# A two-layer attention and network kernel: heads in 64-row halves of the array, one PSUM ring for each reader

## The edit

A head now has rows of its own: six products of 8 rows, then 2 rows of maxima, 50 rows in all, and the two heads of a pair lie at rows 0 and 64 of the stacks. `k_stack` holds each pair once. Score matmuls take 50 rows (48 for the maxima), and tiles and units are issued in pairs that lie in different row halves and write to different banks. The causal mask becomes two matmuls of 64 rows, one of 128 columns and one of 64.

`score_bank`, `max_bank` and `misc` are replaced by two rings: four banks for whatever ScalarE reads, three for whatever VectorE reads, in the order `ACT_ORDER` and `DVE_ORDER`. The values have 18 columns, so that two groups of heads accumulate in one `heads_bank`; the copy, the transpose and the division of heads come once for two groups. The units of layer 0 and its tiles are cut anew (12 units and 12 tiles in a group, before 11 and 11). The projection onto `drive` is computed in two column halves, and the loop over batches is written out.

```diff
-TERM_ROWS = 2 * HEAD_DIM
-MAX_ROW = len(Q_PARTS) * TERM_ROWS
-ROWS = MAX_ROW + 4
+HALF = P // 2
+MAX_ROW = len(Q_PARTS) * HEAD_DIM
+ROWS = MAX_ROW + 2
+V_COLS = 2 * (HEAD_DIM + 1)
...
 UNITS = {
-    0: (((0, (0, 2, 1, 3)), (1, (0, 1)), (1, (2, 3))), ((2, (0,)), (2, (1,)), (2, (2,))),
-        ((2, (3,)), (3, (0,)), (3, (1,))), ((3, (2,)), (3, (3,)))),
-    1: tuple(tuple((qb, (j,)) for j in range(GROUP)) for qb in range(BLOCKS)),
+    0: (((0, (1, 3)), (0, (0, 2)), (1, (1, 3)), (1, (0, 2))), ((2, (1,)), (2, (0,)), (2, (3,)), (2, (2,))),
+        ((3, (1,)), (3, (0,))), ((3, (3,)), (3, (2,)))),
+    1: tuple(((qb, (1,)), (qb, (0,)), (qb, (3,)), (qb, (2,))) for qb in range(BLOCKS)),
 }
...
-    0: (ONE_EACH, ONE_EACH, ((0, 1), (2, 3)), ((0, 1, 2, 3),)),
+    0: (ONE_EACH, ONE_EACH, BY_HALF, BY_HALF),
...
-SCORE_BANKS, MAX_BANKS = 3, 3
+ACT_BANKS, DVE_BANKS = 4, 3
...
-        k_stack = [sb(f"k_stack{n}", [P, PAIRS, 2, TOKENS], BF16) for n in range(2)]
-        v_ones = [sb(f"v_ones{n}", [P, BLOCKS, HEADS, HEAD_DIM + 1]) for n in range(2)]
+        k_stack = [sb(f"k_stack{n}", [P, PAIRS, TOKENS], BF16) for n in range(2)]
+        v_ones = [sb(f"v_ones{n}", [P, BLOCKS * COUPLES, 2, GROUP, V_COLS]) for n in range(2)]
...
+            def open_act(use):
+                wait(pe, act_read, ACT_AT[use] + 1 - ACT_BANKS)
+                return act_bank(use)
+            def open_dve(use):
+                wait(pe, dve_read, DVE_AT[use] + 1 - DVE_BANKS)
+                return dve_bank(use)
...
+            def score_tile(slot, t, k):
...
+                pair, lo = pair_of(group, j // 2), HALF * (j % 2)
+                return pe.matmul(bank_of(("E", slot, t))[:, k * width:(k + 1) * width],
+                                 k_stack[n][lo:lo + ROWS, pair, kb * P:(kb + 1) * P],
+                                 q_stack[n][lo:lo + ROWS, pair, first:TOKENS], start=True, stop=(l == 1))
...
+            def fill_pair(pair):
+                for k in range(2):
+                    for f in pair:
+                        if k < len(heads_of(f)):
+                            kind, slot, at = f
+                            last = (score_tile if kind == "E" else score_unit)(slot, at, k)
+                            if layer_of(slot) == 1:
+                                last.then_inc(act_full if kind == "E" else dve_full, 1)
+                    for narrow in (False, True):
+                        for f in pair:
+                            if layer_of(f[1]) == 0 and k < len(heads_of(f)):
+                                last = mask(f, k, narrow)
+                                if narrow and k == len(heads_of(f)) - 1:
+                                    last.then_inc(act_full if f[0] == "E" else dve_full, 1)
...
+            def times_v(slot):
...
+                pe.wait_ge(act_read, last_tile(slot) + 1)
...
+                if kb == 0 and gp == 0:
+                    pe.wait_ge(heads_free, group // 2 + 1)
+                for j in range(GROUP):
+                    begin, width = prob_at(l, kb, j)
+                    last = pe.matmul(heads_bank[32 * j:32 * j + V_COLS, first:TOKENS],
+                                     v_ones[n][:, kb * COUPLES + g2, gp, j, :],
+                                     probs[slot % P_RING][:, begin:begin + width], start=(kb == 0 and gp == 0),
+                                     stop=(kb == BLOCKS - 1 and gp == 1), skip_group_check=True, tile_position=(0, 32 * j))
+                last.then_inc(pv_done, 1)
...
+            for s in range(SLOTS):
+                for kind, what in order_of(s):
+                    if kind == "fill":
+                        fill_pair(what)
+                    elif kind == "pv":
+                        times_v(what)
+                    elif kind == "max":
+                        turn_max(what)
+                    elif kind == "heads":
+                        turn_heads(what)
+                    elif kind == "side":
+                        side(*what)
```

More of the change, by code:

```diff
@@ L99, in tiles_of, with pair_of @@
     return TILES[layer_of(slot)][slot % BLOCKS]
[L102 to L111, removed]
+def pair_of(group, jp):
+    return 2 * (group % GROUPS) + jp
 ALL_GROUPS = SLOTS // BLOCKS
@@ L135, with heads_of @@
[L135 to L141, removed]
+def heads_of(fill):
+    kind, slot, k = fill
+    return tiles_of(slot)[k] if kind == "E" else units_of(slot)[k][1]
@@ new lines, in half_of, with pairs_of @@
+def half_of(fill):
+    return heads_of(fill)[0] % 2
+def pairs_of(slot):
+    tiles = [("E", slot, t) for t in range(len(tiles_of(slot)))]
+    ahead = slot + LEAD
+    units = [("M", ahead, u) for u in range(len(units_of(ahead)))] if ahead < SLOTS else []
+    rounds = len(tiles) // 2
+    out = []
+    for k in range(rounds):
+        first, end = (2 * (len(units) // 2 * r // rounds) for r in (k, k + 1))
+        out += [tiles[2 * k]] + units[first:end] + [tiles[2 * k + 1]]
+    return [out[k:k + 2] for k in range(0, len(out), 2)]
@@ L167, with order_of @@
 SIDE_STEPS = side_steps()
-def early_misc(slot):
+def order_of(slot):
     group, at = divmod(slot, BLOCKS)
[L173 to L181, removed]
+    pairs = pairs_of(slot)
+    out = [(k / len(pairs), ("fill", pair)) for k, pair in enumerate(pairs)]
+    if slot > 0:
+        out.append((PV_AT, ("pv", slot - 1)))
+    if group > 0 and group % 2 == 0:
+        if at == int(TAKE_HEADS_AT):
+            out.append((TAKE_HEADS_AT % 1, ("take_heads", group // 2 - 1)))
+        if at == int(HEADS_AT):
+            out.append((HEADS_AT % 1, ("heads", group // 2 - 1)))
+    if at == int(MAX_AT) and group + 1 < ALL_GROUPS:
+        out.append((MAX_AT % 1, ("max", group + 1)))
+    out += [(f, ("side", step)) for f, step in SIDE_STEPS[slot]]
+    return [item for _, item in sorted(out, key=lambda x: x[0])]
@@ L192, with enter @@
[L192 to L196, removed]
+ACT_ORDER, DVE_ORDER = [], []
+def enter(kind, what):
+    if kind == "fill":
+        for f in what:
+            (ACT_ORDER if f[0] == "E" else DVE_ORDER).append(f)
+    elif kind == "max":
+        ACT_ORDER.append(("max", what))
+    elif kind == "heads":
+        DVE_ORDER.append(("heads", what))
+    elif kind == "side":
+        chain, step, n = what
+        if step in ACT_READS[chain]:
+            ACT_ORDER.append((chain, step, n))
+        elif step in DVE_READS[chain]:
+            DVE_ORDER.append((chain, step, n))
@@ new lines, with last_tile @@
+for _step in START:
+    enter("side", _step)
+for _s in range(LEAD):
+    enter("fill", [("M", _s, u) for u in range(len(units_of(_s)))])
+    if _s == BLOCKS:
+        enter("max", 0)
+for _s in range(SLOTS):
+    for _kind, _what in order_of(_s):
+        enter(_kind, _what)
+enter("heads", ALL_GROUPS // 2 - 1)
+for _name in E_LAST:
+    enter("side", ("e", _name, BATCHES - 1))
+ACT_AT = {use: k for k, use in enumerate(ACT_ORDER)}
+DVE_AT = {use: k for k, use in enumerate(DVE_ORDER)}
+def last_tile(slot):
+    return ACT_AT[("E", slot, len(tiles_of(slot)) - 1)]
@@ L197, with last_unit @@
+def last_unit(slot):
+    return DVE_AT[("M", slot, len(units_of(slot)) - 1)]
+STACK_DMAS = 2 * len(Q_PARTS) + 2 * len(K_PARTS)
 STACK_DONE = 16 * STACK_DMAS
 def loads_of(chain, batch):
[L202 to L205, removed]
+    return [(chain, batch, t, part, term, half)
+            for t, of in (("q", Q_PARTS), ("k", K_PARTS)) for part in range(3)
+            for term in range(len(of)) if of[term] == part for half in range(2)]
@@ L392, in _ @@
                 sp.dma_start(dst[:], src).then_inc(w_loaded[2], 16)
[L394 to L399, removed]
-            load_minus_ones(0)
+            sp.wait_ge(minus_made, 1)
+            for n in range(2):
+                for a in range(2):
+                    rows = k_stack[n][HALF * a + MAX_ROW:HALF * a + ROWS, :, :]
+                    src = minus_ones[:].rearrange("p (o q) -> p o q", o=1).to_broadcast([2, PAIRS, TOKENS])
+                    sp.dma_start(rows, src).then_inc(minus_loaded[n], 16)
@@ new lines, in load_max_rows @@
+            def load_max_rows(group):
+                n, first = group // GROUPS % 2, pair_of(group, 0)
+                sp.wait_ge(act_read, ACT_AT[("max", group)] + 1)
+                for a in range(2):
+                    rows = q_stack[n][HALF * a + MAX_ROW:HALF * a + ROWS, first:first + 2, :]
+                    sp.dma_start(rows.rearrange("p r (b q) -> p (r b) q", b=BLOCKS),
+                                 max_rows[group % 2][16 * a:16 * a + 16, :]).then_inc(max_loaded[group % 2], 16)
@@ new lines, in _ @@
+            for s in range(SLOTS):
+                if s in (2 * PHASE_SLOTS, 4 * PHASE_SLOTS, 6 * PHASE_SLOTS):
+                    batch = s // (2 * PHASE_SLOTS)
+                    sp.wait_ge(x1_ready, batch)
+                    load_x(x_added, batch, x_added_loaded)
+                    if batch + 1 < BATCHES:
+                        sp.wait_ge(normed_ready["q"], batch + 1)
```

(223 more changed lines are left out.)

761 lines of the change are left out of this document (328 added, 433 removed).

## What the kernel has to compute

```python
x = x + L0_attn(layernorm(x))       # causal, weights are products of low-rank factors
x = x + L0_ffn(layernorm(x))        # y = x @ int4(kernel) + bias + (x @ a) @ b
x = x + L1_attn(layernorm(x))       # Q, K, V, out: circulant matrices plus bias
x = x + L1_ffn(layernorm(x))        # h = relu(x @ W_fc.T)**2; y = h @ W_proj.T; 5 spike steps on y

# either attention, per batch and head (8 channels, 512 queries, 512 keys):
attn = softmax(Q @ K.T / sqrt(8)); out = attn @ V
```

## Where the time went without the edit

| | |
|---|---|
| median of 3 runs | 548.3 us (547.67 to 550.38) |
| profiled execution, its own time | 547.38 us |
| its span in the profile | 545.6 us |
| mean granted TensorE clock | 0.968 |
| TensorE matmul busy | 458.6 us (84%), 3141 instructions |
| VectorE busy | 373.5 us (68%), 818 instructions |
| ScalarE busy | 300.6 us (55%), 602 instructions |
| GpSimd busy | 133.0 us (24%) |
| the chain that ended last | PE 53%, DVE 23%, issue 10%, ACT 5%, DMA 3%, POOL 3%, SPq 2% |

### Its profile

How to read it: one execution, slowest core, us unless ns; L and a number is a source line. 1 busy time by engine, 2 the same in 40 slices (tenths; PEclk the granted TensorE clock), 3 DMA queues, 4 the chain that set the end, 5 groups by cost and what they waited for, 6 DMA issues and landing times.

```text
span 545.6 us, 8521 instructions
## 1 busy us (share of the span) xinstructions
PE 458.6 (84%) x3141; PEld 205.8 (38%) x3141; DVE 373.5 (68%) x818; ACT 300.6 (55%) x602; POOL 133.0 (24%) x150
## 2 busy tenths in 40 slices
PE   4458499978898999989898999899867999998762
PEld 2134255544342244544332345443332334332231
DVE  5056366765698787656998875839977788855335
ACT  2204356635565777565456778556436767667420
POOL 2760230115002402302323204104223200103205
PEclk9998799979999999999999999999989999999977
DMA  1660041004110600410023303200102400000000
GB/s 47 88 141 6 11 78 31 2 4 75 46 40 4 97 20 11 78 36 1 2 62 51 66 2 52 64 7 2 40 4 35 83 2 3 0 1 2 21 0 19
DMA packets 23474, 18.18 MB, mean 33 GB/s; under 512 B 4040, under 2 KB 23192, under 8 KB 23432
## 3 DMA queue, kind: packets, MB, share of 16 engines
q1 hardware_dynamic: 22728, 16.64, 16.0%
q0 software_dynamic: 704, 0.99, 0.9%
HBM read 3.40 MB, written 1.05 MB: 8 GB/s over the span
## 4 chain that ended last, share of the span: by engine, by line
PE 53%; DVE 23%; issue 10%; ACT 5%; DMA 3%; POOL 3%; SPq 2%; POOLq 0%; DVEq 0%
DVE row_max L883 13%; PE heads_bank L772 12%; PE score_bank L755 10%; PE max_bank L717 10%; PE misc L662 3%; PE misc L621 3%; PE misc L615 2%; PE misc L671 2%; PE misc L632 2%; PE misc L738 2%; SPq L423 2%; PE max_bank L720 1%; DMA k_stack<-parts_k 1%; ACT probs L1082 1%; DVE normed_e L918 1%
## 5 line engine op out<-in xcount | busy, mean ns | idle before, releaser
L883 DVE TENSOR_REDUCE row_max<-max_bank 128x1 f32<-128x512 f32 (+3 forms) x432 | 266.5, 664 | 121.3 <-PE max_bank L720 86.8
L1082 ACT ACTIVATE probs<-score_bank 128x512 f32<-128x512 f32 (+1 forms) x432 | 226.6, 587 | 113.6 <-PE score_bank L758 64.7
L717 PE MATMUL max_bank<-k_stack,q_stack 100*128 100x512 bf16 (+3 forms) x512 | 166.7, 348 | 22.7 <-DMA k_stack<-parts_k 13.5
L755 PE MATMUL score_bank<-q_stack,k_stack 100*128 100x512 bf16 (+3 forms) x512 | 162.8, 346 | 4.9 <-ACT probs L1082 3.9
L772 PE MATMUL heads_bank<-probs,v_ones 128*9 128x512 f32 (+3 forms) x1024 | 114.8, 517 | 0.4
L755 PEld LDWEIGHTS score_bank<-q_stack,k_stack 100*128 100x128 bf16 x512 | 49.7, 98 | 110.4 <-ACT probs L1082 57.5
L717 PEld LDWEIGHTS max_bank<-k_stack,q_stack 100*128 100x128 bf16 x512 | 50.3, 99 | 87.4 <-DVE row_max L883 47.7
L720 PE MATMUL max_bank<-mask_qk,ident_bf 128*128 128x128 bf16 x256 | 51.6, 226 | 0.0
L758 PE MATMUL score_bank<-mask_kq,ident_bf 128*128 128x128 bf16 x256 | 50.2, 223 | 0.0
L558 POOL TENSOR_SCALAR spikes<-membrane 128x512 bf16<-128x512 f32 x15 | 26.5, 1773 | 32.6 <-DVE membrane L990 32.6
L1086 ACT COPY heads_t<-heads_bank 128x512 f32<-128x512 f32 x32 | 18.8, 587 | 18.3 <-PE heads_bank L772 17.6
(11 more groups left out here) (178 smaller groups left out, 436.3 us busy)
## 6 DMA issues: line engine op xcount, KB each, us to landing
q_stack<-parts_q SPq DMA_DIRECT2D x48, 128.0 KB
k_stack<-parts_k SPq DMA_DIRECT2D x96, 64.0 KB
x_normed<-in_L_attn_x_dram SPq DMA_DIRECT2D x4, 256.0 KB, 3.9
x_added<-in_L_attn_x_dram SPq DMA_DIRECT2D x4, 256.0 KB, 3.2
out_dram<-result SPq DMA_DIRECT2D x4, 256.0 KB, 2.4
q_stack<-max_rows SPq DMA_DIRECT2D x32, 8.0 KB
q_stack<-zero_rows SPq DMA_DIRECT2D x8, 32.0 KB
raw_fc<-in_L_ffn_W_fc_dram POOLq DMA_DIRECT2D x1, 256.0 KB, 3.7
```

The costliest lines, as they stand in the source:

```text
L717: last = pe.matmul(bank[:, k * width:(k + 1) * width], q_stack[n][0:ROWS, pair, qb * P:(qb + 1) * P], k_stack[n][0:ROWS, pair, half, 0:wid ...
L755: last = pe.matmul(at, k_stack[n][0:ROWS, pair, half, kb * P:(kb + 1) * P], q_stack[n][0:ROWS, pair, first:TOKENS], start=True, stop=(l == 1))
L883: dve.tensor_reduce(to, scores, AX_X, ALU.max).then_inc(unit_read, 1)
L1082: act.activation(to, src, ACT.Exp).then_inc(tile_read, 1)
```

## Measured

Run time went up by 7.3%.

The changed kernel takes 588.3 us as the median of 4 runs (586.85 to 591.42), the kernel before 548.5 us: a ratio of 1.073, with a 95% interval of 1.068 to 1.078. It is slower by 40 us where 82 us less was forecast.

A forecast was written before the change was run, and what follows sets the result against it. VectorE was to become the limit in the middle: 352 us of work, busy about 87%, gives 405 us; the unchanged first 30 and last 31 us add 61, for 466 us, range 438 to 525 us.

The forecast's parts named there:

- The first 30 us and the last 31 us stay: Start and end of the kernel: chains of single steps, taken as unchanged, 61 us of the forecast time.
- loads between phases stay: Between phases: loads remain, one of the reasons given for VectorE being busy only about 87% of the middle stretch.
- Two matmuls in different row halves overlap, and VectorE then sets a slot: Layer 1 slot: eight score matmuls fall to 0.88 us, TensorE's slot from 2.81 to about 1.92, under VectorE's 2.48 us.
- VectorE busy 87% of the middle, hence 466 us: Between first 30 and last 31 us: VectorE's 352 us of work at 87% busy takes 405 us; plus 61 gives 466.
- The way to the other side: Score matmuls: the halves do not overlap at all, time near 560 us; slower overall was given 0.10.
- the doubled masks would cost 25 us: Layer 0, within the no-overlap case: 512 further mask matmuls at about 0.05 us each add 25 us.
- The clock: TensorE: partial overlap or a lower granted clock once it has gaps would land near 510 us; no separate chance given.

## Afterwards

### Why the prediction was wrong

**The main cause** of the 40 us is the loads. The change cuts each load of the query and key stacks into 24 DMAs of 64 KB, each to 8 neighbouring rows, where 18 went to 8 spread or 16 neighbouring rows before. In one batch's loads they move 65 GB/s in place of 103; over the kernel TensorE waits 69.6 us for these loads and the maxima behind them in place of 14.5, and everything behind it waits too. With 12 loads of 16 rows for the same bytes, and the same work for every engine, the changed kernel took 537.9 us instead of 588.3: this way of loading costs 50 us, more than the whole loss of 40. With the 8 rows spread over 16, but still 24 DMAs, it took 569.5 us, so 19 of the 50 us belong to the neighbouring rows. The rest, 31 us, goes with the number and size of the DMAs, which the runs do not part; the old kernel with 12 in place of 6 loads for the queries alone became 16 us slower.

**"The first 30 us and the last 31 us stay", and "loads between phases stay".** This is the step that failed and gave the wrong sign. The forecast took the start as chains of single steps and the loads as what they had been; its sum has no term for their new shape, and that shape cost 50 us. The first stacks land at 46.6 us, before at 32.3, and the first exponent starts at 61.5 us, before at 43.5, so that 18 of the 40 us are lost by then. With loads of 16 rows the first exponent starts at 46.1 us.

**Two matmuls in different row halves overlap, and VectorE then sets a slot.** Right for such a slot. In layer 1 a slot without side steps falls from 2.81 us to 2.48, VectorE's time for four maxima, as forecast.

**VectorE busy 87% of the middle, hence 466 us.** Wrong even without the loads' fault. With loads of 16 rows VectorE is busy 352 of 477 us between the first 30 us and the last 31, 74%; before it was 352 of 485, 73%. In a phase of layer 1 it reaches 84% (48.00 of 57 us), in one of layer 0 only 73% (42.66 of 58.1). One pattern, a slot in which nothing else happens, was taken for the whole. With loads of 16 rows, shortening VectorE's work by 61.5 us took only 23 us off, so it limits only a part; issuing the score matmuls of layer 1 twice, which takes the overlap's gain back, cost 12.7 us. In layer 0 a phase in the middle of the program lasts 58.1 us, as before (57.5), and 57.5 us with all masks left out. What holds it there is not shown.

**The way to the other side.** The forecast feared that the halves would not overlap, and that the doubled masks would cost 25 us. Neither happened: the halves overlap, and without any masks the kernel with loads of 16 rows took 538.7 us, no less than with them. The time did end on the other side, by a way the forecast did not name.

**The clock.** The forecast allowed for a lower granted clock. It fell from 0.968 to 0.848, and was 0.885 with loads of 16 rows. Twice as many score matmuls in layer 1 raised this to 0.921 over the kernel and the time by 12.7 us. The cost of the lower clock, apart from the work that changes it, was not isolated.

### What to carry to other kernels

When a layout in SBUF changes for the sake of the matmuls, cost the DMAs that fill it anew: how many there are, how many rows each writes, and whether these rows are neighbours; equal bytes are not equal time. Look also at the small transfers that queue behind them: here two DMAs of 4 KB held up the whole pipeline for nearly 6 us. And a slot in steady flow shows what a faster engine could bring there, not over the whole kernel: with the loads put right, the busy share of VectorE, the next engine, moved over the whole stretch by one point (73% to 74%) where 87% was forecast.

### What the runs showed of the hardware

- DMAs from SBUF to 8 neighbouring rows held the DMA engines busy 0.51 of the time at 65 GB/s, to every second of 16 rows 0.30 at 83 GB/s, with packets of the same size.
- Matmuls of 48 and 50 rows at rows 0 and 64, into different banks, start together (both at 486.64 us in the changed kernel); matmuls of 100 rows followed each other at 0.22 us.
- With 1024 mask matmuls left out of the kernel with loads of 16 rows, the granted clock fell from 0.885 to 0.840 over the kernel, and TensorE's busy time only from 426.6 to 422.6 us; the time was 538.7 us, with them 537.9.
